# One-hots of the picked slot from 16-bit source numbers in three spaced runs

## The edit

The picked slot's source numbers are converted from int32 to int16 and not to float32, and are laid out as three runs of 172 elements with a pitch of 174. Each one-hot is written as one run of 516 bfloat16 elements and not 512; the four more columns are not used by any product. The load brings 516 numbers.

```diff
+PICK_RUNS, PICK_RUN, PICK_PITCH = 3, 172, 174
+PICK_COLS = PICK_RUNS * PICK_RUN
...
-        pick = carve(slots_at, PICK_RING * PICK_BLOCKS * BE // 2).bitcast(BF16).rearrange("p (k a e) -> p k a e", k=PICK_RING, a=PICK_BLOCKS)
-        slots_at += PICK_RING * PICK_BLOCKS * BE // 2
-        pick_int, pick_src = carve(slots_at, BE).bitcast(I32), carve(slots_at + BE, BE)
+        pick = carve(slots_at, PICK_RING * PICK_BLOCKS * PICK_COLS // 2).bitcast(BF16)\
+            .rearrange("p (k a e) -> p k a e", k=PICK_RING, a=PICK_BLOCKS)
+        slots_at += PICK_RING * PICK_BLOCKS * PICK_COLS // 2
+        pick_int = carve(slots_at, PICK_COLS).bitcast(I32)
+        slots_at += PICK_COLS
+        pick_src = carve(slots_at, PICK_RUNS * PICK_PITCH // 2).bitcast(I16)\
+            .rearrange("p (r e) -> p r e", r=PICK_RUNS)[:, :, 0:PICK_RUN]
...
-                sp.dma_start(pick_int, src_row[:, bass.ds((LOOP * lap + PICKED) * BE, BE)].partition_broadcast(P)).then_inc(pick_loaded, DMA)
+                sp.dma_start(pick_int, src_row[:, bass.ds((LOOP * lap + PICKED) * BE, PICK_COLS)].partition_broadcast(P)).then_inc(pick_loaded, DMA)
...
+            def in_runs(a):
+                return a.rearrange("p (r e) -> p r e", r=PICK_RUNS)
+
             def know_pick(lap):
 
                 dve.wait_ge(pick_loaded, DMA * lap)
-                dve.tensor_copy(pick_src, pick_int).then_inc(pick_known, 1)
+                dve.tensor_copy(pick_src, in_runs(pick_int)).then_inc(pick_known, 1)
                 dve.wait_ge(pick_known, lap)
 
             def mark_pick(lap, n):
 
                 dve.wait_ge(pick_used, len(PICKS) * (lap - 1) + n + 1)
                 first, blocks = PICKS[n]
-                for a in range(first, first + blocks):
-                    last = dve.tensor_scalar(pick[:, n % PICK_RING, a - first, :], pick_src, node_no[:, a:a + 1], None, ALU.is_equal)
+                for a in range(blocks):
+                    last = dve.tensor_scalar(in_runs(pick[:, n % PICK_RING, a, :]), pick_src, node_no[:, first + a:first + a + 1],
+                                             None, ALU.is_equal)
                 last.then_inc(pick_ready, 1)
```

More of the change, by code:

```diff
@@ L9 @@
 I32 = mybir.dt.int32
+I16 = mybir.dt.int16
 U32 = mybir.dt.uint32
```

## The program it belongs to

```python
src, dst = (edge_index[0], edge_index[1])
msg_input = jnp.concatenate([node_feats[src], edge_sh, edge_radial], axis=-1)
h = jax.nn.silu(msg_input @ W1 + b1)
h = jax.nn.silu(h @ W2 + b2)
messages = h @ W3 + b3
aggregated = jax.ops.segment_sum(messages, dst, num_segments=node_feats.shape[0])
```

## The kernel as it stood

| | |
|---|---|
| median of 3 runs | 3268.11 us (3262.86 to 3285.47) |
| profiled execution, its own time | 3284.56 us |
| its span | 3282.8 us |
| busy TensorE / VectorE / ScalarE / GpSimd | 2840.3 / 1974.8 / 1590.4 / 1567.7 us |
| share of the chain that ended last: GpSimd's gathers (L659) | 38% |
| granted TensorE clock, mean | 0.939 |

### Profiler output for the unedited kernel

One profiled execution on the slowest core, in us unless ns is written; L12 is line 12 of the kernel. 1 busy time (PEld: TensorE's weight loads), 2 busy tenths in 40 slices (PEclk: granted clock), 3 DMA queues, 4 the chain that ended last, 5 costly groups with the idle time before them and its releaser, 6 DMA issues.

```text
span 3282.8 us, 66009 instructions
## 1 busy us (share of the span) xinstructions
PE 2840.3 (87%) x21771; PEld 2266.0 (69%) x21771; DVE 1974.8 (60%) x3229; ACT 1590.4 (48%) x2617; POOL 1567.7 (48%) x1563
## 2 busy tenths in 40 slices
PE   4499999949989957889988888899899888899886
PEld 3377777739989944667666666666676666666675
DVE  5999999873445544555555555555555555555526
ACT  2588888722332224444444444444444444444455
POOL 4000000000000027777777777777777777777750
PEclk9999999979999977999999999999999999999986
DMA  3133333329979944444444444444444545444420
GB/s 115 51 157 152 142 157 157 149 105 368 365 312 368 360 144 99 114 109 119 113 115 113 120 120 114 111 114 116 115 117 114 123 118 114 114 117 113 115 53 23
DMA packets 204770, 477.12 MB, mean 145 GB/s; under 512 B 47655, under 2 KB 99033, under 8 KB 185708
## 3 DMA queue, kind: packets, MB, share of 16 engines
q1 hardware_dynamic: 153573, 422.33, 37.6%
q0 software_dynamic: 50144, 52.47, 10.1%
q10 hardware_dynamic: 1001, 1.66, 0.1%
HBM read 339.87 MB, written 136.41 MB: 145 GB/s over the span
## 4 chain that ended last, share of the span: by engine, by line
POOL 39%; PE 30%; issue 15%; DVE 11%; DMA 2%; ACT 2%; POOLq 1%; DVEq 1%; ACTq 0%
POOL arena L659 38%; PE ps L791 13%; PE ps L810 6%; DVE arena L1899 2%; PE ps L964 2%; DMA arena<-m_tab,m_idx 2%; DVE stageT L1875 2%; PE ps L976 1%; PE ps L991 1%; PE ps L983 1%; PE ps L954 1%; PE ps L1063 1%; PE ps L699 1%; PE ps L1040 0%; PE ps L687 0%
## 5 line engine op out<-in xcount | busy, mean ns | idle before, releaser
L659 POOL DMA_INDIRECT arena<-m_tab,m_idx x1463 | 1482.1, 1013 | 1578.4 <-issue 1570.5
L2144 DVE TENSOR_TENSOR_SCAN arena<-arena,ps 128x512 f32<-128x512 f32 x391 | 500.4, 1280 | 864.6 <-ACT ps L1347 708.5
L991 PEld LDWEIGHTS ps<-weights,arena 128*128 128x128 f32 x3128 | 431.2, 200 | 206.3 <-issue 204.4
L1342 ACT ACTIVATE arena<-ps,weights 128x512 f32<-128x512 f32 x391 | 268.8, 687 | 566.0 <-PE ps L976 565.9
L791 PE MATMUL ps<-arena 128*128 128x195 bf16 (+1 forms) x4802 | 481.7, 248 | 32.2 <-DVE arena L1841 31.6
L2124 DVE TENSOR_SCALAR arena<-arena,node_no 128x512 bf16<-128x512 f32 x1225 | 507.1, 482 | 0.0
L964 PE MATMUL ps<-ends,arena 128*128 128x192 bf16 x4900 | 460.5, 252 | 0.0
L791 PEld LDWEIGHTS ps<-arena 128*128 128x128 f16 x4802 | 416.9, 98 | 63.0 <-DVE arena L1841 31.7
L954 PE MATMUL ps<-ident,arena 128*64 128x128 f32 x1564 | 251.4, 286 | 230.3 <-DMA arena<-m_tab,m_idx 227.8
L976 PE MATMUL ps<-arena,weights 81*128 81x512 f32 x782 | 436.7, 642 | 0.2 <-ACT arena L1342 0.2
L964 PEld LDWEIGHTS ps<-ends,arena 128*128 128x128 bf16 x4900 | 427.8, 101 | 5.4
(11 more groups left out here) (275 smaller groups left out, 2218.0 us busy)
## 6 DMA issues: line engine op xcount, KB each, us to landing
arena<-count_d SPq DMA_DIRECT2D x98, 1568.0 KB, 8.6
arena<-keep_d SPq DMA_DIRECT2D x391, 256.0 KB
count_d<-arena SPq DMA_DIRECT2D x49, 1568.0 KB, 5.1
scan_rows<-arena SPq DMA_DIRECT2D x391, 128.0 KB
arena<-m_tab,m_idx POOLq DMA_INDIRECT x1463
arena<-attr_in SPq DMA_DIRECT2D x391, 34.0 KB
arena<-src_row SPq DMA_DIRECT2D x25, 256.0 KB
wide<-hT_d SPq DMA_DIRECT2D x1, 1617.0 KB
```

The costliest lines, as they stand in the source:

```text
L659: pool.indirect_dma_start(m_rows[:, k, t, :], None, m_tab, bass.IndirectOffsetOnAxis(ap=m_idx[:, k, t:t + 1].bitcast(U32), axis=0))\
L991: last = pe.matmul(m_back[k % BACK_RING][:, t * D:(t + 1) * D], m_scan[:, k % SCAN_RING, t * P:(t + 1) * P], W("W3"), start=True, stop=True)
L2144: dve.tensor_tensor_scan(m_scan[:, k % SCAN_RING, :], m_mask[:, k % MASK_RING, :], m_term[k % TERM_RING], before, ALU.mult, ALU.add).then_ ...
```

## Expected

GpSimd's gathers were taken to bound the last layer's edge stage. 1400 gathers x 66 ns = 92 us, less some 6 us for small copies, gave about 86 us off: 3182 us, range 3165 to 3232.

## On the chip

Change in run time: -2.8%.

The kernel after takes 3182.25 us (median of 10 runs, 3166.86 to 3193.39) against 3273.0 us of the kernel before (10 runs, 3262.86 to 3292.27): a ratio of 0.9716, with a 95% interval of 0.9686 to 0.9746. The forecast was 3182 us.

A forecast was written before the change was run, and what follows sets the result against it.

The forecast's parts named there:

- in the quiet: Last layer's edge stage: gathers not beside a batch of six one-hots, put at 0.94 us each.
- second path: One-hot writes: VectorE read as using another path to memory, which GpSimd needs to write descriptors; 0.41 us per 512 elements.
- packing pairs: One-hots after the change: 2-byte elements taken in twos, without the second path, keeping 0.41 us each.
- the small copies that still collide: Edge stage: small copies still colliding after the change, taking some 6 us from the 92 us gain.
- Four elements at a time over both paths: One-hots: rival with about 0.21 us each, roughly half the excess staying, some 45 us off, 3223 us; no separate chance.
- the excess: Gathers of the edge stage: mean time over the quiet, 1011 - 944 = 67 ns a gather, 3.75 us a lap.
- One element per cycle: One-hots: rival with 0.8 us each, VectorE delaying TensorE in nine slots a lap, about 3310 us; slower by over 1%: 0.04.

## Afterwards

### Why the prediction was right

The main cause of the measured outcome: the one-hots of the kernel before lengthened GpSimd's gathers, whose rate sets the message stage, and those of the kernel after do not. A gather fell from 1011 to 944 ns in the mean, 1,463 gathers from 1482.1 to 1385.2 us, and the way from the first to the last of them from 1926.9 to 1830.0 us; the median time fell by 91 us.

**What bounds the stage.** The prediction had GpSimd's gathers as the bound, since it hardly waited for anybody while TensorE waited for rows. Shown: gaps between gathers are 0.3 us before and after, and the 96.9 us off the gathers' own time are the 96.9 us off the phase. That TensorE could follow was right too: from 1600 to 3000 us it still waits 111 us for rows, from 150.

**What held the gathers up.** The clearest case in the kernel before is one gather and one batch; GpSimd's timeline and VectorE's, start us, us:

```profile
2125.52 0.94 POOL L659 DMA_INDIRECT arena<-m_tab,m_idx  x1 [0.30 <-issue]
2126.77 2.47 POOL L659 DMA_INDIRECT arena<-m_tab,m_idx  x1 [0.30 <-issue]
2129.54 0.94 POOL L659 DMA_INDIRECT arena<-m_tab,m_idx  x1 [0.31 <-issue]
```

```profile
2126.68 2.44 DVE L2124 TENSOR_SCALAR arena<-arena,node_no 128x512 bf16<-128x512 f32 x6
```

The batch ends at 2129.12 us and the gather at 2129.24: it took 1.53 us longer than in the quiet and ended 0.12 us after the batch, so it was held over several one-hots in a row. With 40 of 49 one-hots left out, gathers took 951 ns. With the float32 source in three spaced runs they took 944 ns although the one-hots were 1.6 times as long (4.01 us for six), so it is not VectorE being busy that matters, and the gain doesn't need the 16-bit source. What is left is the way in which VectorE goes to memory; the prediction's second path is a reading of these times, which no trace shows by itself. The Trainium skill (page SBUF — State Buffer, section Who interferes with whom) says that VectorE and GpSimd share a pair of ports, that VectorE takes it only in its two-port modes (or with two inputs from SBUF), and that whoever of the two comes second then blocks for the whole instruction. The traces agree for the float32 one-hots, with 359 gathers of 1.0 us or more in one run of 512 and two in three spaced runs. For the 16-bit ones in one run, which by the rate rule cited below use both ports too, they show little of it: 30 such gathers.

**The rate of the one-hots.** They were to keep 0.41 us by packing pairs, and did: 2.40 us for six of 516 elements against 2.44 for six of 512. The conversion was given 0.7 us and took 0.69. The Trainium skill (page VectorE: DVE Perf Modes, section What auto-detection actually checks) lets the engine pack pairs if every tensor is of 16 bits with a step of one, and use both ports if the outermost dimensions of source and output are both even or equal. Three runs against one run of 516 are neither, two runs are; the runs agree, with 470 ns and 375 ns for the same 16-bit elements, and with 0.67 us in a batch for float32 in three runs, which loses both.

**The sum.** 1400 gathers x 66 ns gave 92 us, and the small copies that still collide were to give 6 us back. In the profiled runs the first term came out as 96.9 us over all 1,463 gathers, and nothing was given back: from 1600 to 3000 us no gather of the kernel after takes more than 0.961 us. So the terms and the mechanism bear the forecast out, but that 3182 was met to under 1 us is luck: the forecast took 86 us from 3268 us, the median of three runs, while the medians of ten fell by 91 us from 3273.0, and the two profiled spans differ by 102.5 us.

**The two rivals were mis-sized.** "Four elements at a time over both paths" was to keep half of the excess and end at 3223 us. With 16-bit numbers in one run the one-hots came down to 0.27 to 0.34 us in a batch (forecast 0.21), which reads as four at a time with waits, and the kernel takes 3179.8 us with gathers of 948 ns: it brings the whole gain within the uncertainty. The step that failed took the excess as proportional to the time for which the path is held. Float32 one-hots cut into halves, with as many elements in all, bring gathers from 1011 to 948 ns and the time to 3186.8 us, so the total doesn't count as such, and the length of one instruction does. It isn't the whole of it: a lone long one-hot, with the rest of its batch left out, cost the gathers about 30 ns, one in a batch of long ones 77 ns, and each half 2 ns (estimates from the timelines). "One element per cycle" was given 0.8 us per one-hot, six and a scan in 6.1 us, and 3310 us; measured were 0.67 us, 5.2 us in all, and 3189.2 us. The estimate doubled the fixed part of an instruction too (0.67 against 0.40 us for the same 516 elements leaves 0.13 us that doesn't double, an estimate). At the gathers' new pace a slot is 4.65 us (56 x 1.245 / 15), so a batch of six with its scan passes it by some 0.5 us. That the six slots of a lap without a batch make it up is an argument; measured is that the gather phase was not longer than that of the kernel after (1829.7 against 1830.0 us).

**What stays open.** Each part of the change alone is as good as both within the intervals (0.9727 with the 16-bit numbers alone, 0.9754 with the three runs alone, 0.9716 with both); whether the runs of 172 are worth a few microseconds beyond the 16-bit numbers isn't settled. The gather phase was 1830.0 us with both and 1835.8 us with the 16-bit numbers alone, one profiled run of each. And why GpSimd gets in between short instructions but can be held until the end of a batch of long ones, though VectorE spends about as much fixed time on each, wasn't found.

### What to carry to other kernels

Where GpSimd's indirect transfers set the pace, look at their spread, not only at the mean: a quarter of them longer than a sharp minimum, nearly all beside the same VectorE instruction (351 of 359), points to a collision, and it hardly shows in VectorE's own times. Leaving most of those instructions out tells whether it is one. It can be taken away without making VectorE faster: by 16-bit operands, by shorter instructions, or by a source of three spaced runs against an output of one run, even at a lower rate (float32 one-hots 1.6 times as long, kernel 2.5% faster). Two spaced runs did not change the rate so (375 ns against 470). Judge such a change by the time of the gathers, and the rate of VectorE's instructions only by whether it still fits its slots.

### What the runs showed of the hardware that was not expected

- The collision isn't proportional. One-hots of 0.41 us back to back in fives and sixes lengthened gathers by 67 ns in the mean; as halves, at 0.30 to 0.32 us each and ten or twelve to a batch, by 4 ns.
- The loser changes. Of 98 batches of six long float32 one-hots 81 took 2.43 to 2.50 us and 17 up to 2.67, and gathers waited. Six 16-bit ones in one run took 1.64 to 2.05 us (uneven, which reads as VectorE waiting), and gathers hardly waited.
- In the run with one one-hot of each batch, the zeroing of the ring ahead of the laps (3.90 us, a fill with no source) stood beside a gather of 5.89 us, where 0.94 is the rule. It was seen once.
- The two long gathers of the kernel after (3.02 and 3.56 us) stand beside subtractions of two float32 tensors in the first lap (3.45 and 3.40 us each). Conversions of the same 3,136 elements at one element per cycle (3.4 us) stood beside gathers of 0.94 us. Both were only seen in the trace; no run isolates them. GpSimd's line and VectorE's for the longer one:

```profile
1256.26 3.56 POOL L666 DMA_INDIRECT arena<-m_tab,m_idx  x1 [0.30 <-issue]
```

```profile
1255.60 3.40 DVE L2118 TENSOR_TENSOR ybuf<-ybuf,ends 128x3136 f32<-128x3136 f32 x1
```
